# A graph network's edge loops: compare keys and reciprocal read from a PSUM bank

### Which function is being tuned?

```python
def _ln(x, g, b):
    m = jnp.mean(x, axis=-1, keepdims=True)
    v = jnp.var(x, axis=-1, keepdims=True)
    return (x - m) * jax.lax.rsqrt(v + LN_EPS) * g + b
...
x = features * (out_deg ** (-0.5))[:, None]
agg = jnp.zeros_like(features).at[dst].add(x[src])
...
e = _ln(_mlp(edge_feat, edge_enc_w0, ...), edge_enc_g, edge_enc_beta)
for s in range(S):                       # S = 2, D = 64
    ce = jnp.concatenate([e, n[senders], n[receivers]], axis=-1)
    e = e + _ln(_mlp(ce, edge_blk_w0[s], ...), edge_blk_g[s], edge_blk_beta[s])
    agg = jax.ops.segment_sum(e, receivers, num_segments=num_nodes)
    cn = jnp.concatenate([n, agg], axis=-1)
    n = n + _ln(_mlp(cn, node_blk_w0[s], ...), node_blk_g[s], node_blk_beta[s])
```

### What does the change do?

A PSUM bank `keys` takes a copy of the 64 compare keys, of the partition key (in `edge_step`), and the reciprocal of the deviation. The two one-hot compares and the multiply by the reciprocal read these from PSUM; the one-hot `oha`, a compare with a scalar per partition, becomes an operation of two tensors. To free the bank, `t_ps` of the first layer and `agg_ps` of the edge steps go from two banks to one, and their writers wait for the tile before instead of the one before that. The second bias is added by VectorE as it was.

```diff
 first_layer:
-        red, sd, rs = (sb(k, [P, 8]) for k in ("red", "sd", "rs"))
+        red, sd = (sb(k, [P, 8]) for k in ("red", "sd"))
-        at_ps, agg_ps = ps("atps"), ps("aggps")
-        h_ps, y_ps, t_ps = ([ps(f"{k}{i}") for i in range(2)] for k in ("hps", "yps", "tps"))
+        at_ps, agg_ps, t_ps, keys = ps("atps"), ps("aggps"), ps("tps"), ps("keys")
+        h_ps, y_ps = ([ps(f"{k}{i}") for i in range(2)] for k in ("hps", "yps"))
...
-                    wait(pe, e_ok, n.back(2))
+                    wait(pe, e_ok, n.back(1))
...
-                    v.tensor_tensor(ohb[n.b][:, :, :], row_f[:, 0:WIN].rearrange("p (j w) -> p j w", j=1).broadcast_to([P, 8, WIN]),
+                    v.tensor_tensor(ohb[n.b][:, :, :], keys[:, 0:WIN].rearrange("p (j w) -> p j w", j=1).broadcast_to([P, 8, WIN]),
...
-                    v.reciprocal(rs[:, :], sd[:, :]).then_inc(r_ok, 1)
+                    v.reciprocal(keys[:, WIN + 8:WIN + 16], sd[:, :]).then_inc(r_ok, 1)
...
-                                    rs[:, :].rearrange("p (i c d) -> p i c d", c=2, d=1).broadcast_to([P, TILES, 2, D]),
+                                    keys[:, WIN + 8:WIN + 16].rearrange("p (i c d) -> p i c d", c=2, d=1).broadcast_to([P, TILES, 2, D]),
...
+                v.tensor_copy(keys[:, 0:WIN], row_f[:, 0:WIN]).then_inc(zeroed, 1)
 edge_step:
-        h_ps, y_ps, t_ps, agg_ps = ([ps(f"{k}{i}") for i in range(2)] for k in ("hps", "yps", "tps", "aggps"))
+        h_ps, y_ps, t_ps = ([ps(f"{k}{i}") for i in range(2)] for k in ("hps", "yps", "tps"))
+        agg_ps, keys = ps("aggps"), ps("keys")
...
-                    wait(pe, added, n.back(2))
+                    wait(pe, added, n.back(1))
...
-                    v.tensor_scalar(oha[n.half][:, :], dlb[n.b][:, :], part64[:, 0:1], None, ALU.is_equal).then_inc(oha_ok, 1)
+                    v.tensor_tensor(oha[n.half][:, :], dlb[n.b][:, :], keys[:, WIN:WIN + 1].broadcast_to([P, CHUNK]),
+                                    ALU.is_equal).then_inc(oha_ok, 1)
...
-                    v.tensor_tensor(ohb[n.b][:, :, :], row_f[:, 0:WIN].rearrange("p (j w) -> p j w", j=1).broadcast_to([P, 8, WIN]),
+                    v.tensor_tensor(ohb[n.b][:, :, :], keys[:, 0:WIN].rearrange("p (j w) -> p j w", j=1).broadcast_to([P, 8, WIN]),
...
-                    v.reciprocal(rs[:, :], sd[:, :]).then_inc(r_ok, 1)
+                    v.reciprocal(keys[:, WIN + 8:WIN + 16], sd[:, :]).then_inc(r_ok, 1)
...
-                                    rs[:, :].rearrange("p (j d) -> p j d", d=1).broadcast_to([P, 8, D]), ALU.mult).then_inc(t_ok, 1)
+                                    keys[:, WIN + 8:WIN + 16].rearrange("p (j d) -> p j d", d=1).broadcast_to([P, 8, D]), ALU.mult).then_inc(t_ok, 1)
...
-                ins.then_inc(zeroed, 1)
+                v.tensor_copy(keys[:, 0:WIN], row_f[:, 0:WIN])
+                v.tensor_copy(keys[:, WIN:WIN + 1], part64[:, :]).then_inc(zeroed, 1)
+                dve.wait_ge(zeroed, 1)
```

More of the change, by code:

```diff
@@ L985, in turn @@
                         return
-                    wait(pe, e_ok, n.back(2))
+                    wait(pe, e_ok, n.back(1))
                     for i in range(TILES):
                         for c in range(2):
-                            ins = nc.tensor.matmul(t_ps[n.half][64 * c:64 * c + 64, P * i:P * i + P], gx[n.b][:, i, c, 0:D],
+                            ins = nc.tensor.matmul(t_ps[64 * c:64 * c + 64, P * i:P * i + P], gx[n.b][:, i, c, 0:D],
                                                    ident[:, :], start=True, stop=True)
@@ L1090, in finish @@
                     landed(dve, e_out, n.back(4))
-                    v.tensor_scalar(e[n.b][:, :], t_ps[n.half][:, :], col("g"), col("beta"), ALU.mult, ALU.add).then_inc(e_ok, 1)
+                    v.tensor_scalar(e[n.b][:, :], t_ps[:, :], col("g"), col("beta"), ALU.mult, ALU.add).then_inc(e_ok, 1)
                 def body(n):
@@ L1098, in body @@
                     finish(n.back(4))
+                v.tensor_copy(keys[:, 0:WIN], row_f[:, 0:WIN]).then_inc(zeroed, 1)
                 v.memset(agg[:, :], 0.0).then_inc(zeroed, 1)
-                dve.wait_ge(zeroed, 1)
+                dve.wait_ge(zeroed, 2)
                 last = rounds(dve, body, count_sb, 2)
@@ L1219, in sums @@
                     wait(pe, t_ok, n)
-                    wait(pe, added, n.back(2))
+                    wait(pe, added, n.back(1))
                     for c in range(2):
                         for i in range(TILES):
-                            ins = nc.tensor.matmul(agg_ps[n.half][0:D, WIN * c:WIN * c + WIN], t[n.b][:, i, c, :],
+                            ins = nc.tensor.matmul(agg_ps[0:D, WIN * c:WIN * c + WIN], t[n.b][:, i, c, :],
                                                    ohb[n.b][:, TILES * c + i, :], start=i == 0, stop=i == TILES - 1)
@@ L1332, in add_sums @@
                             wait(dve, one_added, n)
-                        v.scalar_tensor_tensor(a, agg_ps[n.half][0:D, WIN * c:WIN * c + WIN], col("g")[0:D, :], a,
+                        v.scalar_tensor_tensor(a, agg_ps[0:D, WIN * c:WIN * c + WIN], col("g")[0:D, :], a,
                                                ALU.mult, ALU.add).then_inc(done, 1)
@@ L1349, in _ @@
                 for b in range(QUAD):
-                    ins = v.memset(win[b][:, :], 0.0)
-                ins.then_inc(zeroed, 1)
+                    v.memset(win[b][:, :], 0.0)
+                v.tensor_copy(keys[:, 0:WIN], row_f[:, 0:WIN])
+                v.tensor_copy(keys[:, WIN:WIN + 1], part64[:, :]).then_inc(zeroed, 1)
+                dve.wait_ge(zeroed, 1)
                 last = rounds(dve, body, count_sb, 2)
```

### What does the profiler show before the change?

One profiled execution on the slowest core, in us unless ns is written; L12 is line 12 of the kernel. 1 busy time (PEld: TensorE's weight loads), 2 busy tenths in 40 slices (PEclk: granted clock), 3 DMA queues, 4 the chain that ended last, 5 costly groups with the idle time before them and its releaser, 6 DMA issues. The chain is left out here.

```text
span 16883.2 us, 198008 instructions
## 1 busy us (share of the span) xinstructions
PE 10157.2 (60%) x54062; PEld 7812.2 (46%) x54062; DVE 5610.8 (33%) x11256; ACT 5548.5 (33%) x8589; POOL 9164.9 (54%) x9433
## 2 busy tenths in 40 slices
PE   5867777777767755555555555556555555555556
PEld 4656666666666633333433333334333333333334
DVE  5633333333333322333323333333233333333332
ACT  0033333333333333333323333333333333333334
POOL 0056666666666345555555555553566666666663
PEclk9965555555555566666666666666677777777777
DMA  2021111111111122222222222222222222222221
GB/s 63 10 34 35 35 35 35 34 36 35 35 35 35 30 59 65 66 66 66 67 64 65 66 66 66 66 66 61 56 56 58 57 57 57 57 57 56 57 57 33
DMA packets 1524349, 867.44 MB, mean 51 GB/s; under 512 B 1064819, under 2 KB 1221748, under 8 KB 1523842
## 3 DMA queue, kind: packets, MB, share of 16 engines
q1 hardware_dynamic: 1221426, 588.90, 13.2%
q0 software_dynamic: 301056, 257.50, 8.9%
q10 hardware_dynamic: 1808, 20.32, 0.4%
HBM read 635.63 MB, written 246.07 MB: 52 GB/s over the span
## 5 line engine op out<-in xcount | busy, mean ns | idle before, releaser
L1207 POOL DMA_INDIRECT edge_blk_g<-sender_part,edge_blk_lst x6272 | 6127.4, 977 | 4806.8 <-DMA edge_blk_lst<-tile_lists 2160.7
L936 POOL DMA_INDIRECT fl_gx<-sender_x,fl_lst x3136 | 3024.0, 964 | 1875.7 <-issue 902.3
L1223 PE MATMUL edge_blk_aggps<-edge_blk_ohb,edge_blk_t 128*64 128x64 f32 x12544 | 1372.3, 256 | 1821.9 <-issue 1816.8
L1278 ACT ACTIVATE edge_blk_sq<-edge_blk_yb 128x512 f32<-128x512 f32 x784 | 493.5, 629 | 5717.6 <-DVE edge_blk_yb L1313 5260.6
L1333 DVE SCALAR_TENSOR_TENSOR agg<-edge_blk_aggps,vecs,agg 64x64 f32 x1568 | 433.5, 276 | 5761.5 <-remote 5364.0
L1242 PE MATMUL edge_blk_yps<-w_edge_blk,edge_blk_h 128*128 128x128 f32 x6272 | 1213.1, 353 | 1719.5 <-ACT edge_blk_h L1286 1308.5
L1223 PEld LDWEIGHTS edge_blk_aggps<-edge_blk_ohb,edge_blk_t 128*64 128x64 f32 x12544 | 1120.4, 165 | 2196.4 <-issue 2127.9
L1272 ACT ACT_TABLE_LOAD x1568 | 2011.7, 1283 | 51.3 <-PEq L73 23.6
L1257 PE MATMUL edge_blk_hps<-ident,edge_blk_g 128*128 128x128 f32 x6272 | 1105.3, 294 | 1339.3 <-issue 1325.2
L1242 PEld LDWEIGHTS edge_blk_yps<-w_edge_blk,edge_blk_h 128*128 128x128 f32 x6272 | 1036.5, 250 | 1878.0 <-ACT edge_blk_h L1286 1432.7
L1257 PEld LDWEIGHTS edge_blk_hps<-ident,edge_blk_g 128*128 128x128 f32 x6272 | 1005.6, 210 | 1821.0 <-issue 1802.8
(11 more groups left out here) (229 smaller groups left out, 11501.4 us busy)
## 6 DMA issues: line engine op xcount, KB each, us to landing
edge_blk_e<-edge_state SPq DMA_DIRECT2D x784, 256.0 KB
edge_state<-fl_e SPq DMA_DIRECT2D x392, 256.0 KB
edge_blk_g<-sender_part,edge_blk_lst POOLq DMA_INDIRECT x6272
edge_blk_dlb<-local_dst SPq DMA_DIRECT2D x1568, 64.0 KB
edge_state<-edge_blk_new SPq DMA_DIRECT2D x392, 256.0 KB
fl_gx<-sender_x,fl_lst POOLq DMA_INDIRECT x3136
edge_blk_win<-receiver_part SPq DMA_DIRECT2D x1568, 16.0 KB
fl_attr<-attr_slots SPq DMA_DIRECT2D x392, 32.0 KB
```

What stands on the lines that cost most here:

```text
L936: pool.indirect_dma_start(out=gx[n.b][:, j % TILES, j // TILES, D:], out_offset=None, in_=xg_d, in_offset=bass.IndirectOffsetOnAxis(ap=lst ...
L1207: pool.indirect_dma_start(out=g[n.b][:, i, 64 * c:64 * c + 64], out_offset=None, in_=ps_d, in_offset=bass.IndirectOffsetOnAxis(ap=lst[n.b] ...
L1223: ins = nc.tensor.matmul(agg_ps[n.half][0:D, WIN * c:WIN * c + WIN], t[n.b][:, i, c, :], ohb[n.b][:, TILES * c + i, :], start=i == 0, stop ...
```

### What were the times without the change?

| what | value |
|---|---|
| time, median of 3 runs | 16856.0 us (16846.49 to 16856.79) |
| the profiled execution's own time | 16885.01 us |
| its span | 16883.2 us |
| busy: TensorE (PE) | 10157.2 us, 60% |
| busy: GpSimd (POOL) | 9164.9 us, 54% |
| busy: VectorE (DVE) | 5610.8 us, 33% |
| busy: ScalarE (ACT) | 5548.5 us, 33% |
| TensorE's granted clock, mean | 0.675 of full speed |

### Faster or slower?

Change in run time: +1.1%.

| | kernel before | changed kernel |
|---|---|---|
| time, median of 6 runs | 16862.47 us (16846.49 to 16896.27) | 17040.86 us (17034.98 to 17068.84) |
| ratio | 1 | 1.0107 (95% interval 1.0094 to 1.0120) |
| span of the profiled execution | 16883.2 us | 17029.5 us |

The change makes the kernel 1.07% slower. The gathers, which answer to the earlier trace rows, did get shorter: the first fence is from the page of the changed kernel (busy us, mean ns | idle before), the second from its view of line 1209, GpSimd's gathers of the edge steps (ns min/median/max, first and last start; then idle us, times, by what ended it).

What follows compares the result with a forecast made beforehand. The prediction took the edge loops as bound by GpSimd's flat run of gathers plus a pause set by the rest of the pipeline. Of 260 us at most it kept 170: 16856 - 170, about 16690 us, range 16540 to 16880.

Steps and rivals of the forecast that it cites:

- The gathers fall to their median, 260 us at most: GpSimd's gathers: means fall to the 945 ns median, saving 200 us in edge loops and 60 us in first layer.
- The pauses swallow a third, and 170 us remain: GpSimd's pauses: finishing earlier, it waits longer for its list; two thirds of the 260 us gain, 170 us, is kept.
- The first one-hot, 0.21 us longer, is ahead of TensorE's need: VectorE's first one-hot per edge tile: goes from 0.48 to about 0.69 us, but is done before TensorE needs it.
- The single banks cost nothing, as they are emptied long before TensorE writes them again: Two accumulators losing their second bank: emptied in the same round, microseconds before TensorE writes again; counted as nothing.
- The strongest way to the other side, 17020 us: Edge loops: one-hot's extra 0.21 us on each of 784 tiles' path, pauses take whole gain; 165 us more. Slower: 0.14.

### Why was the prediction wrong?

The main cause: in the second edge step the shorter gathers let GpSimd reach the end of its lists before SyncE has issued the next one, and the pauses that follow cost more than the gathers saved. From 12000 to 16550 us of the trace the gathers' mean went from 999 to 943 ns. The next list was issued after the last gather of the tile before had ended for 99 of 358 tiles, against 3 of 372 before. GpSimd's waits for lists went from 0.6 to 469.8 us, and though its other waits shrank, its idle time there grew from 1581.0 to 1848.5 us. With a useless fill of 459 ns, and a wait for it, added to GpSimd's work for each tile of the second step, the changed kernel took 16900.77 us instead of 17021.97 us on the same chip, and these waits shrank from 464.3 to about 46 us. With the multiply by the reciprocal put back in SBUF the gathers took 976 ns, the waits were 164.5 us and the kernel took 16923.57 us.

- *The gathers fall to their median, 260 us at most.* Right, and a little more: 977 to 943 ns in the edge steps and 964 to 943 ns in the first layer, 276.1 us together (210.5 and 65.6), and the longest gather 959 ns for 1467. The Trainium skill has a rule for this in "SBUF — State Buffer", section "Who interferes with whom": a VectorE instruction with two SBUF inputs contends with a GpSimd instruction that reads SBUF, and one with at most one SBUF input, outside the 2-port modes, doesn't. The traces agree: with the multiply alone back at two SBUF inputs the longest gather was 1433 ns again.
- *The pauses swallow a third, and 170 us remain.* This is the step that failed. The pauses swallowed all of it and more: 340.6 us more idle time for 210.5 us less work in the edge steps. I had taken a gather that ends earlier as a longer wait at worst, for a list that comes when it comes. In the second step there was no such wait before; the list was there. Gathers that end a tile 0.45 us earlier (eight times 56 ns) turned no wait for a list into one of 6.1 us, 77 times in that window. I had the waits for lists as one sum over both steps (2160.7 us) and didn't ask which step had them: 1970.2 us of it lay in the first, where they hardly changed (1929.0 us after), while the loss came in the second, which got 167.0 us longer.
- *The first one-hot, 0.21 us longer, is ahead of TensorE's need.* Its length was right, 682 ns. Its share in the loss isn't settled: with the single bank and this one-hot alone the kernel took 1.0047 of the time before, but 173.9 us of list waits came with it. It isn't needed for most of the loss: with the one-hot put back, and two banks for the sums in the second step, the rest of the change still cost 0.83%, beside 1.19% for the whole.
- *The single banks cost nothing, as they are emptied long before TensorE writes them again.* The price was right for the sums of the edge steps: alone, that edit took 0.9979 (0.9964 to 0.9994) of the time before. The reason was not: TensorE did wait for VectorE to empty the bank, 1940.9 us in that run and 1804.5 us in the changed kernel. That wait looks like the culprit and isn't. The first layer's single bank wasn't tried alone; that layer's gathers and idle time together grew by 7.0 us.
- *The strongest way to the other side, 17020 us.* The time was nearly met (17040.86 us), in part by luck: the pauses did take the whole gain, and in the edge steps 130.1 us above it, which was not in its sum, while its other half, the one-hot on the path of every tile, wasn't shown.

What stays open: why an end that is earlier by less than 1 us for each tile costs a pause of 6 us. The timeline suggests that SyncE's issues go slowly while gathers run and quickly behind them (one pair of loads took 2.90 us to issue among gathers, the next pair 1.14 us in the pause), so that a list not yet issued when the gathers end costs the rest of that queue and its landing; that was read from single stretches, not tested. With the list waits down to about 46 us the kernel with the fill was still at 1.0040, 53.9 us above the kernel before; what makes up that rest (the fill's own time, the one-hot, these and other waits) no run separates. Nor does one tell whether the fill helps by its length or as a break in the row of gathers.

### What carries over to other kernels?

An engine that works off a queue of lists in one long run isn't for that reason alone the bottleneck: look, stage by stage, at what it meets when it ends earlier, and whether that is there already or is issued by an engine behind. Where one stage shows no wait for a transfer (0.6 us here) and another shows nearly all of it, a speed-up can open that wait in the first (469.8 us). And a large new wait in a table of waits (1804.5 us here) is a cause only when it alone, on the kernel before, moves the time.

### What did the hardware show that was not expected?

In some stretches in which GpSimd issues gathers without a break, TensorE hardly issues. In the kernel before (TensorE's timeline, start us, us, [idle before]) one tile's sums, which take 1.15 us for 16 matmuls elsewhere in that trace, take 9.1 us:

```profile
14002.87 0.22 PE L1223 MATMUL edge_blk_aggps<-edge_blk_ohb,edge_blk_t 128*64 128x64 f32 x1 [0.51 <-issue]
14004.28 0.22 PE L1223 MATMUL edge_blk_aggps<-edge_blk_ohb,edge_blk_t 128*64 128x64 f32 x1 [1.20 <-issue]
14006.39 0.22 PE L1223 MATMUL edge_blk_aggps<-edge_blk_ohb,edge_blk_t 128*64 128x64 f32 x1 [1.89 <-issue]
...
14010.64 1.35 PE L1223 MATMUL edge_blk_aggps<-edge_blk_ohb,edge_blk_t 128*64 128x64 f32 x11 [1.06 <-issue]
```

The last gather of that stretch ended at 14007.79 us, and TensorE's pace is back 2.9 us later. No run here tells what the engines share in such a stretch.

The two chips of the experiments differ more than most of the effects: the kernel before took 16705.98 us on one and 16885.49 us on the other, 1.1% apart. On the second chip its two medians, 16885.49 and 16846.87 us, are 0.2% apart.
